# The sums over the partitions two tiles later on TensorE, the inverse roots spread over the tiles behind

**Profiler page.** How to read it: one execution, slowest core, us unless ns; L and a number is a source line. 1 busy time by engine, 2 the same in 40 slices (tenths; PEclk the granted TensorE clock), 3 DMA queues, 4 the chain that set the end, 5 groups by cost and what they waited for, 6 DMA issues and landing times.

```text
span 2825.1 us, 59069 instructions
## 1 busy us (share of the span) xinstructions
PE 2662.2 (94%) x14082; PEld 2175.5 (77%) x14082; DVE 2227.5 (79%) x5655; ACT 2227.5 (79%) x5148; POOL 1871.9 (66%) x1237
## 2 busy tenths in 40 slices
PE   5999999999899999999999999999999999999996
PEld 3877778777787777877777787777877778777775
DVE  4787888878788787887877788788877888878786
ACT  5787878888688787887877788787877888878785
POOL 3676766767567676766757667676675766767665
PEclk9999999999999999999999999999999999999998
DMA  8988999899889999998989989898989889998896
GB/s 261 222 212 221 215 221 222 217 215 218 206 210 213 218 219 219 222 219 215 215 199 222 220 209 223 216 223 214 219 208 215 215 217 221 222 219 219 213 219 157
DMA packets 304581, 611.07 MB, mean 216 GB/s; under 512 B 52536, under 2 KB 234080, under 8 KB 304201
## 3 DMA queue, kind: packets, MB, share of 16 engines
q1 hardware_dynamic: 303049, 602.96, 89.2%
q10 hardware_dynamic: 1152, 3.97, 0.4%
HBM read 513.17 MB, written 3.52 MB: 183 GB/s over the span
## 4 chain that ended last, share of the span: by engine, by line
PE 73%; DVE 10%; issue 9%; ACT 4%; DMA 1%; DVEq 1%; POOL 1%; ACTq 0%; SPq 0%; POOLq 0%
PE banks L882 70%; DVE banks L741 3%; PE banks L853 3%; ACT banks L444 2%; DVE lo_all L712 2%; DVE own L717 2%; DVE num L741 1%; ACT hi_all L432 1%; DVE lab_rows L730 1%; ACT sq_all L425 1%; DVE rden L755 0%; ACT banks L469 0%; DVEq L739 0%; DMA halves<-own 0%; DMA raw_all<-L_conv_train_feats 0%
## 5 line engine op out<-in xcount | busy, mean ns | idle before, releaser
L741 DVE CUSTOM_DVE_ANT_0 banks<-banks,labb 121x484 f32<-121x484 f32 x1920 | 1271.0, 666 | 547.3 <-ACT banks L444 539.4
L444 ACT ACTIVATE banks<-banks 121x484 f32<-121x484 f32 x1920 | 1077.2, 561 | 542.8 <-PE banks L882 537.5
L882 PE MATMUL banks<-hi_all,te_hi 128*121 128x484 f32 x3840 | 1174.2, 387 | 27.0 <-issue 11.9
L882 PE MATMUL banks<-hi_all,te_lo 128*121 128x484 f32 x3840 | 1163.9, 384 | 0.0
L882 PE MATMUL banks<-lo_all,te_hi 128*121 128x484 f32 x3840 | 1161.4, 384 | 1.0 <-issue 1.0
L576 POOL TENSOR_TENSOR tsc_all<-raw_all,rkb 128x968 f32<-128x968 f32 x483 | 1102.2, 2282 | 28.7 <-DMA rkb<-rkd 28.7
L882 PEld LDWEIGHTS banks<-hi_all,te_hi 128*121 128x121 f32 x3840 | 699.3, 184 | 183.3 <-DVE num L741 22.3
L882 PEld LDWEIGHTS banks<-hi_all,te_lo 128*121 128x121 f32 x3840 | 706.7, 184 | 145.9
L882 PEld LDWEIGHTS banks<-lo_all,te_hi 128*121 128x121 f32 x3840 | 705.5, 184 | 147.2 <-issue 1.2
L570 POOL TENSOR_TENSOR mate<-sq_all 128x484 f32<-128x484 f32 x243 | 299.7, 1233 | 546.3 <-DVE lo_all L712 536.0
L712 DVE TENSOR_TENSOR lo_all<-tsc_all,hi_all 128x968 fp32r<-128x968 f32 x481 | 605.2, 1258 | 0.0
(11 more groups left out here) (66 smaller groups left out, 535.2 us busy)
## 6 DMA issues: line engine op xcount, KB each, us to landing
raw_all<-L_conv_train_feats SPq DMA_DIRECT2D x494, 484.0 KB, 8.5
rkb<-rkd SPq DMA_DIRECT2D x485, 242.0 KB, 6.5
labb<-labd SPq DMA_DIRECT2D x482, 228.8 KB
halves<-own SPq DMA_DIRECT2D x243, 121.0 KB, 8.1
halves<-mate SPq DMA_DIRECT2D x242, 121.0 KB, 8.2
own<-mate SPq DMA_DIRECT2D x242, 121.0 KB, 5.9
te_both<-L_conv_test_feat SPq DMA_DIRECT2D x17, 484.0 KB, 9.5
te_both<-L_conv_train_labels SPq DMA_DIRECT2D x32, 226.9 KB, 7.0
```

The lines of the kernel that those rows point to most:

```text
L444: act.activation(bank, bank, ACT.Exp, accum_out=column(den, par, s, t)).then_inc(exped, 1)
L741: dve.tensor_tensor_reduce(out=s_bank[(s * JT + t) % BANKS], in0=s_bank[(s * JT + t) % BANKS], in1=labb[s % LAB][:, :], scale=1.0, scalar=0.0,
L882: mm = pe.matmul(s_bank[(s * JT + t) % BANKS], te_part(te, par, c, t), part[:, c, :], start=(k == 0), stop=(k == 5))
```

**Timings so far.**

- time, median of 3 runs: 2825.88 us
- the profiled execution's own time: 2826.9 us
- its span: 2825.1 us
- TensorE matmuls busy: 2662.2 us (94%)
- VectorE busy: 2227.5 us (79%)
- ScalarE busy: 2227.5 us (79%)
- GpSimd busy: 1871.9 us (66%)
- TensorE's mean granted clock: 0.985 of full speed
- DMA: 611.07 MB, mean 216 GB/s

**Task.**

```python
tr = tr / jnp.sqrt(jnp.einsum('bij,bij->bj', tr, tr))[:, None, :]
te = te / jnp.sqrt(jnp.einsum('bij,bij->bj', te, te))[:, None, :]
sim = jnp.einsum('bij,bik->bjk', te, tr)
sim = sim.reshape(nseq, p2, nmem, p2).transpose(2, 0, 1, 3)
p = jax.nn.softmax(softmax_temp * sim, axis=3)
pmt_down = jnp.einsum('mnij,mnj->mni', p, labels_down).reshape(nmem, nseq, wf, hf)
pmt = _bilinear(pmt_down, (wl, hl))
mean = jnp.mean(pmt, axis=0, keepdims=True)
std = jnp.std(pmt, axis=0, ddof=1, keepdims=True)
certainty = jnp.exp(ALPHA / (1.0 + std ** 2) - ALPHA)
return certainty * mean + test_scores
```

**Change tried.** On TensorE `norm` moves from behind the last tile of pair 2 to behind the second tile (t = 1) of pair 3 (FOLDS is 3); `lay_lines` stays behind pair 2. On VectorE the 11 root steps, which stood one to a tile from (u, t) = (3, 0) to (5, 2), now stand one to a tile from (3, 3) to (5, 1), then two in (5, 2) and two in (5, 3).

```diff
+        def root_steps(u, t):
+
+            at = (u - FOLDS) * JT + t - (JT - 1)
+            return () if at < 0 else (at,) if at < 7 else (2 * at - 7, 2 * at - 6)
...
-                            if u >= 3 and (u - 3) * JT + t < RSQ:
-                                inverse_root(n2 * (TWO // U) + (s // U + 2), (u - 3) * JT + t)
+                            for step in root_steps(u, t):
+                                inverse_root(n2 * (TWO // U) + (s // U + 2), step)
...
                     for t in range(JT):
                         scores(q, s, par, t, n if i == 0 and u == 0 else None)
-                    if u == 2:
-                        norm(n2 * (TWO // U) + (s // U + 2), (s // U + 2) * FOLDS, n2, n + 1 if i == 1 else None)
-                        if i == 2:
-                            lay_lines(n)
+                        if u == FOLDS and t == 1:
+                            norm(n2 * (TWO // U) + (s // U + 2), (s // U + 2) * FOLDS, n2, n + 1 if i == 1 else None)
+                    if i == 2 and u == 2:
+                        lay_lines(n)
```

**After the run.** Change in run time: -3.7%.

The changed kernel takes 2719.74 us (median of 4 runs, 2716.04 to 2722.70) against 2825.73 us before (median of 4 runs, one more than above): a ratio of 0.9625, with a 95% interval from 0.9605 to 0.9646, or 106 us less.

A forecast was written before the change was run, and what follows sets the result against it. TensorE was taken to set the pace, 94% of the span busy. 2825.9 - 91 (wait before the sums) - 20 (clock) + 3 (new waits) = about 2718 us, range 2695 to 2768 us.

The forecast's parts named there:

- The main cause: TensorE's idle time before the sums, awaiting VectorE's last fold: two tiles in between take 91 of 95.8 us.
- The clock term: TensorE at half clock after long waits, 1.65 us each: about 20 us back if a fifth to a third of bodies pay.
- The cost of later roots: Last root step one tile (1.3 us) and one step (0.3 us) later; GpSimd's scaling absorbs it, nothing taken off.
- the way on which the change could have lost: Later roots make GpSimd's scaling miss its slot in each body: about 2858 us; slower by over 0.3% given 0.03.
- the 3 us that were set aside: Allowance for new waits in all, as the faster loop asks more of the transfers: 3 us added.

**Why the time came out as forecast, and which terms were off.**

**The main cause held, and its size too.** The prediction said that TensorE stood idle before the sums for want of VectorE's last fold, that the fold was late only by VectorE's distance behind TensorE, and that two tiles in between would take 91 of the 95.8 us. The wait went to 5.4 us, which is 90.4 us of the 106 us. Moving the sums alone, with the root steps left in their old places, gave 2715.76 us, against 2719.74 us for the whole change; moving the root steps alone gave 2831.19 us against 2827.74 us, with a wait of 105.7 us. So the new place of the sums is the cause, and the new places of the root steps are no part of it.

**That it is VectorE's distance, and how much, was shown by taking one tile instead of two.** Before, the wait was 1.95 to 1.98 us in 15 of the 16 first bodies of a sequence (4.13 us in the first of all) and 0.8 to 1.35 us in the other 64. With one tile of 1.31 us in between, 13 first bodies waited 0.64 to 0.66 us, three at the start of a round 3.3 to 3.5 us, two more bodies under 1 us and the rest 0.12 us at most: 19.8 us in the list of waits, and 2740.64 us. A wait that shrinks by just the length of what is put in front of it is a wait for something that was already on its way. At the three round starts the distance was longer than before, which the prediction did not foresee; with two tiles the four round starts still waited 0.2 to 1.75 us. These and a wait of 1.65 us in one other body are 5.0 of the 5.4 us that were left.

**The clock term was right in kind, its size was not worked out, and it came too large.** The prediction took one wait of 1.98 us, found 1.65 us lost behind it at half clock, and expected about 20 us back if a fifth to a third of the 80 bodies lost that much. Its own share gives 26 to 44 us; 20 us would be 12 bodies. In the trace of before 13 bodies lost time in this way, all among the 16 that waited 1.95 us or more, and 1.4 us on average; none of the bodies that waited 1.35 us or less did. Counted over the whole trace, the groups of two score matmuls at less than full pace (slow groups) cost 26.9 us before and 13.1 us after: 13.8 us came back, not 20. Behind the sums it was 18.3 us before and 1.7 us after; elsewhere, mostly at the start of the program and of the rounds, it rose from about 9 to about 11 us. A list of the waits would have set the most that could pay, 16 bodies, but not the count: with the root steps moved alone, 16 bodies again waited 1.95 us or more, and 7 of them had slow groups behind. That idle time is the reason was shown by filling the wait in the 16 first bodies of the kernel before with matmuls of no use: the kernel took 2809.56 us against 2827.74 us, 18 us less with more work, and behind the 14 waits that were covered no slow group was left.

**The cost of later roots was put at nothing, and it was small.** In the changed kernel GpSimd waits 50.9 us for its roots, in place of 28.7 us, and TensorE waits for no scaled pair. The 28.7 us were one wait at the start of the program, which the prediction did not see; in the loop scaling now waits 21.6 us in 29 waits, where it had none before. So the way on which the change could have lost, scaling that misses its slot in each body, with a time of 2858 us, did not come about. (That time comes out only if the 1.6 us a body named for it are the whole wait, 0.4 us over the fold's 1.2 us, and not 1.6 us more, as the prediction has it.) But the root steps moved alone did cost 0.2% (0.08 to 0.32%), with 9.9 us more of the wait before the sums: they put VectorE a little further behind, a way that the prediction had not named. VectorE loses the time in operations that meet one of GpSimd: a subtraction that took 2.18 us took 2.37 us, and the wait in its body went from 0.86 to 1.06 us. With the sums behind the second tile that distance is covered. Whether the later root steps cost anything there is open: the sums moved alone took 4.0 us less than the whole change, and the intervals overlap.

**The sum came out close in part by luck.** Forecast 91 + 20 - 3 = 108 us, measured 106 us. The wait was worked out and met; the clock term did not follow from the prediction's own share, and was 6 us too large. TensorE's other waits grew by 2.0 us, of the 3 us that were set aside. The measured terms make 90.4 + 13.8 - 2.0 = 102.2 us, so about 4 us of the gain have no account, and they make up for most of what the clock term was too large by.

**What to carry to other kernels.**

When the engine that sets the pace waits for a small job at the end of another engine's queue, first ask how far that engine runs behind; if the distance is one or two work units, put that many units of its own work in front of the wait, where buffers and the later user allow it. List the wait's length case by case and not only as a mean: the lengths tell how many units are needed (here one for most bodies, two for one in five, and at the start of a round two were not quite enough), and which waits may also drop TensorE's clock (here those of 1.95 us and more before the change, in 13 of 16 cases). Steps that hang on the moved job need not move with it, if their engine comes to them after the job is done anyway: with the sums moved and the root steps left in place the kernel took 2715.76 us.

**What the runs showed of the hardware.**

Whether a wait drops TensorE's clock is not a matter of its length alone. Three of the 15 waits of 1.95 to 1.98 us in the kernel before left no stretch of slow groups behind; in the changed kernel a wait of 1.75 us did, with a granted clock of 0.51, and one of 1.65 us did not. With the root steps moved alone, 9 of the 14 waits of 1.95 to 1.98 us left none; with the sums moved alone, a wait of 2.23 us left one and a wait of 2.28 us did not. TensorE's timeline of the changed kernel behind its waits of 1.75 and 1.65 us, the slow one first:

```profile
1392.05 0.83 PE L858 MATMUL banks<-own,hots 128*32 128x121 f32 x24 [1.75 <-DVE own L722]
1392.81 0.98 PE L887 MATMUL banks<-hi_all,te_hi 128*121 128x484 f32 x2
1393.59 1.01 PE L887 MATMUL banks<-hi_all,te_lo 128*121 128x484 f32 x2
...
2187.76 0.83 PE L858 MATMUL banks<-own,hots 128*32 128x121 f32 x24 [1.65 <-DVE own L722]
2188.52 0.70 PE L887 MATMUL banks<-hi_all,te_hi 128*121 128x484 f32 x2
2189.06 0.60 PE L887 MATMUL banks<-hi_all,te_lo 128*121 128x484 f32 x2
```

At the lower level two 484-column matmuls take 0.80 us from start to start, or 0.40 us each: in the kernel before, behind a wait of 1.97 us, one group starts at 242.98 us and the next at 243.78 us. The Trainium skill ("TensorE: Matmul & The Clock Gate", section "Back-to-back issue gap") gives the gap from one matmul to the next at the lower clock ("cold"), taken in isolation, as its columns divided by 1.2 GHz, an estimate of 0.403 us here; the trace agrees.

VectorE's subtraction for the low parts (L712 before, L717 after) grew from 1258 to 1359 ns on average, though it does the same work. Its row on the page of before:

```profile
L712 DVE TENSOR_TENSOR lo_all<-tsc_all,hi_all 128x968 fp32r<-128x968 f32 x481 | 605.2, 1258 | 0.0
```

One of them took 2.40 us where the usual one takes 1.16 us, while GpSimd worked on a product of its own. VectorE's and GpSimd's timelines of the changed kernel:

```profile
1448.48 2.40 DVE L717 TENSOR_TENSOR lo_all<-tsc_all,hi_all 128x968 fp32r<-128x968 f32 x1
...
1454.48 1.16 DVE L717 TENSOR_TENSOR lo_all<-tsc_all,hi_all 128x968 fp32r<-128x968 f32 x1
```

```profile
1448.22 1.63 POOL L598 TENSOR_TENSOR prods<-one,other 110x660 f32<-110x660 f32 x1
```

GpSimd's product ends at 1449.85 us, and the subtraction ends 1.03 us after that, nearly a whole one of 1.16 us. The Trainium skill ("SBUF — State Buffer", section "SBUF: two separate sides") says that VectorE and GpSimd share a pair of ports, that whichever of a VectorE operation with two SBUF inputs and a GpSimd operation that reads SBUF starts first holds it for its whole length, and that the other waits. These rows agree with that. The mean rose because such meetings became more: of the 481 subtractions 72 took 1.3 us or more before and 157 after, and each of these began while an operation of GpSimd was running. Both moves have a part in it: the mean was 1281 ns with the root steps moved alone, in a loop as long as before, and 1305 ns with the sums moved alone, in a loop as short as that of the whole change.
